# Row maxima lifted into the query operand by VectorE alone, and paired score units issued in alternating rounds

### What does this kernel compute?

```
x_norm = modulate(_ln(x), shift_a, scale_a)
q, k, v = split(x_norm @ W_qkv + b_qkv)              # 16 heads of 16 channels
attn_w = softmax(einsum('bhqd,bhkd->bhqk', q, k) * scale)
x = x + gate_a * (einsum('bhqk,bhkd->bqhd', attn_w, v) @ W_proj + b_proj)
q_c = _ln(x) @ W_qc + b_qc                            # the same over the 77 context tokens
k_c, v_c = split(_ln(context) @ W_kvc + b_kvc)
x = x + attention(q_c, k_c, v_c) @ W_cproj + b_cproj
x = x + gate_m * (gelu(modulate(_ln(x), shift_m, scale_m) @ W_mlp1 + b_mlp1) @ W_mlp2 + b_mlp2)
```

### What was edited?

Three things change. VectorE reads the turned maxima in PSUM and writes `lifted` itself, `maxima * unit + q`, one instruction for each of the two halves; the copies on ScalarE, the addition on GpSimd and their semaphore are gone. On TensorE a unit of `s` or `p` becomes a generator that yields after each round (a round has one matmul for each of the unit's two row groups), and two units that follow each other with no other TensorE stage between them and lie in opposite row groups are issued round by round in turn. `MERGE` and `PLACES` are new lists throughout, so the merged order of stages and the banks differ from the first lines on.

```diff
 MERGE = (
-    (0, 2), (1, 2), (2, 2), (3, 2), (2, 1), (1, 2), (2, 1), (3, 1), (0, 1), (3, 1), (0, 1), (1, 2), (3, 2), (2, 2), (0, 1), (3, 1),
...
+    (0, 2), (3, 2), (1, 2), (2, 2), (0, 1), (3, 1), (2, 2), (1, 1), (3, 1), (1, 1), (0, 1), (3, 2), (1, 2), (0, 2), (2, 1), (1, 4),
...
 PLACES = (
-    "012013201203102602460241260241026014214602642640126043640460462406340646032460360404260246023403460106450140625260523234"
...
+    "012031203412024026124012460230640246240362043406304620460264072472042040246240760246020423402643064067260435063206410234"
...
+ON_TENSOR = ("ln", "k", "q", "v", "maxT", "proj", "up", "down", "ctx_k", "ctx_v", "context", "gate_rows", "mods", "pv")
...
+def partners(order):
+
+    first, of = None, {}
+    for st in order:
+        if st[0] in ("s", "p"):
+            if first and row_half(first) != row_half(st):
+                of[first], first = st, None
+            else:
+                first = st
+        elif st[0] in ON_TENSOR:
+            first = None
+    return of
...
-            def lift(b, l, c, m):
-
-                s, to = b % SLOTS, lifted[b % SLOTS][m][:]
-                brought(pool, ("maxT", b, l, c, m))
-                g.tensor_tensor(to, to, q[s][:, m, :].unsqueeze(1).to_broadcast([P, 2, N]), ALU.add).then_inc(max_lifted[s], 1)
...
-            def max_apart_out(b, l, c, m):
-
-                s, key = b % SLOTS, ("maxT", b, l, c, m)
-                ps = one(full(act, key))
-                for h in range(2):
-                    last = a.activation(lifted[s][m][:, h, :], ps[:, 0:N], ACT.Copy, scale=unit[:, h:h + 1])
-                reads(last, key)
...
+            def lift(b, l, c, m):
+
+                s, key = b % SLOTS, ("maxT", b, l, c, m)
+                ps = one(full(dve, key))
+                for h in range(2):
+                    last = d.scalar_tensor_tensor(lifted[s][m][:, h, :], ps[:, 0:N], unit[:, h:h + 1], q[s][:, m, :], ALU.mult, ALU.add)
+                reads(last, key)
...
             def scores(b, l, c, m, u):
...
                         last = t_.matmul(ps[:, i, :], q[s][quarter(j), m, t * P:(t + 1) * P], k[s][quarter(j), m].rearrange("p a n -> p (a n)"),
                                          start=True, stop=True, tile_position=(32 * j, 0))
+                    fills(last, key)
+                    yield
                 else:
                     for t in range(NT):
                         for i in range(2):
...
-                fills(last, key)
+                        if t == NT - 1:
+                            fills(last, key)
+                        yield
...
             def weights(b, l, c, m, u):
...
-                    pe.wait_ge(max_lifted[s], nth(b, 8, (l * 2 + c) * 2 + m))
+                    brought(pe, ("maxT", b, l, c, m))
                 ps = two(free(pe, key))
                 for n in range(2):
                     for i in range(2):
...
-                fills(last, key)
+                    if n == 1:
+                        fills(last, key)
+                    yield
+
+            def unit_of(st):
+
+                return scores(*st[1:]) if st[0] == "s" else weights(*st[1:])
...
-                elif st[0] == "s":
-                    scores(*st[1:])
+                elif st[0] in ("s", "p"):
+                    if st in PARTNER:
+                        for _ in zip_longest(unit_of(st), unit_of(PARTNER[st])):
+                            pass
+                    elif st not in PARTNER.values():
+                        for _ in unit_of(st):
+                            pass
```

More of the change, by code:

```diff
@@ L1 @@
 from contextlib import ExitStack
+from itertools import zip_longest
 import numpy as np
@@ L160 @@
 PLACES = (
-    "012013201203102602460241260241026014214602642640126043640460462406340646032460360404260246023403460106450140625260523234"
-    "026701624023460246201426402342354205264014620454010420123204320120123232301201020430623042306204320642014620106241246142"
-    "064204562406204626026016204212614624623462024164206720462426416402645014602562602045064230461021321643146216402043602463"
-    "012306412604154213232304234024632010216420120462067426426016014267240461026043670430642602640124604206232604304600467012"
-    "406426742072402246014264204501264106420674570240672360426701426120312640236023452306306450146201501012320432063230120632"
-    "046704610642067601264064262406456042064602064065420430460460264026412612460462026430304630641260245042604267450264010462"
-    "40624026102460234630461230642643610245010101012301010101010"
+    "012031203412024026124012460230640246240362043406304620460264072472042040246240760246020423402643064067260435063206410234"
+    "620142601456204236402346012364206342063402640723042732640723012013010101230140142046164062146056245012640146012643063403"
+    "460264026145261462602464042601624064234624626412604520426426454620452601402642021640267012640123023460216430142612640234"
+    "601230641204210246014623406704236407601640230120124067420426024607420624042064267204624010421042612306240364046204602430"
+    "624064206240162452602416204520152340324062014265012304304620146126431214621260124617042145230142346016423012401230461064"
+    "106401460121260410462164126124601462026402602467204624204270462024164262462640214602026404261406242046101642360461260346"
+    "20432640724601760427064026501426061240120102301010232323232"
 )
+ON_TENSOR = ("ln", "k", "q", "v", "maxT", "proj", "up", "down", "ctx_k", "ctx_v", "context", "gate_rows", "mods", "pv")
 def row_half(st):
     return st[5] % 2
+def partners(order):
[9 more added lines that the diff above has]
+    return of
 class Places:
@@ L216, in assign @@
         name = st[0]
-        if name in ("ln", "k", "q", "v", "maxT", "proj", "up", "down", "ctx_k", "ctx_v", "context", "gate_rows", "mods"):
+        if name in ON_TENSOR and name != "pv":
             banks.give(st)
@@ L250 @@
 BANKS, PROBS, NMAX = assign(ORDER)
+PARTNER = partners(ORDER)
 def build(nc, ins, out):
@@ L347, in build @@
         kc_roped, kc_masked = slots("kc_roped"), slots("kc_masked")
-        halved, normed, max_lifted = slots("halved"), slots("normed"), slots("max_lifted")
+        halved, normed = slots("halved"), slots("normed")
         cond_load, cols_load, rows_load, first_mods, rest_mods, w_ln_load = (
@@ L580, in stage @@
                     add_bias(*st[1:])
-                elif st[0] == "maxT":
-                    lift(*st[1:])
                 elif st[0] == "k" and st[2] == 1:
@@ L708, in _ @@
                     kc_out(*st[1:])
-                elif st[0] == "maxT":
-                    max_apart_out(*st[1:])
                 elif st[0] == "p":
@@ L926, in stage @@
                     row_max(*st[1:])
+                elif st[0] == "maxT":
+                    lift(*st[1:])
                 elif st[0] == "mix":
@@ L1211, in _ @@
                     ctx_v(*st[1:])
-                elif st[0] == "s":
-                    scores(*st[1:])
+                elif st[0] in ("s", "p"):
[5 more added lines that the diff above has]
+                            pass
                 elif st[0] == "maxT":
                     max_t(*st[1:])
-                elif st[0] == "p":
-                    weights(*st[1:])
                 elif st[0] == "pv":
```

### What did one profiled run look like?

How to read it: one execution, slowest core, us unless ns; L and a number is a source line. 1 busy time by engine, 2 the same in 40 slices (tenths; PEclk the granted TensorE clock), 3 DMA queues, 4 the chain that set the end, 5 groups by cost and what they waited for, 6 DMA issues and landing times.

```text
span 846.1 us, 16271 instructions
## 1 busy us (share of the span) xinstructions
PE 812.1 (96%) x6505; PEld 589.5 (70%) x6505; DVE 607.2 (72%) x1167; ACT 441.8 (52%) x755; POOL 209.7 (25%) x249
## 2 busy tenths in 40 slices
PE   3999999999999999999999999999999999989998
PEld 3765578678867566677778666677777766665887
DVE  4587886775688899974853788976867788989700
ACT  1437744754345666577154657566432566557421
POOL 5111322332221213222120212323322221232300
PEclk9999997999999999999999999999999999999999
DMA  9720003000000000001000000000000000000000
GB/s 309 256 102 2 2 5 108 6 26 25 26 1 26 1 2 2 9 2 33 26 1 26 14 1 5 5 10 2 1 1 1 1 1 2 2 1 2 1 26 25
DMA packets 17233, 23.11 MB, mean 27 GB/s; under 512 B 4115, under 2 KB 13312, under 8 KB 17160
## 3 DMA queue, kind: packets, MB, share of 16 engines
q1 hardware_dynamic: 15624, 21.67, 7.7%
q10 hardware_dynamic: 1536, 0.41, 0.2%
HBM read 19.95 MB, written 2.13 MB: 26 GB/s over the span
## 4 chain that ended last, share of the span: by engine, by line
PE 80%; DVE 12%; issue 4%; ACT 2%; DMA 1%; POOL 1%; ACTq 1%; DVEq 0%; POOLq 0%
PE psum L994 21%; PE psum L1137 13%; PE psum L1092 10%; PE psum L1063 8%; PE psum L1116 7%; PE psum L1126 6%; PE psum L1003 3%; PE psum L986 3%; DVE hT L856 2%; DVE nmax L834 2%; PE psum L1069 2%; DVE hT L838 2%; PE psum L1078 2%; ACT probs L668 2%; PE psum L1144 2%
## 5 line engine op out<-in xcount | busy, mean ns | idle before, releaser
L668 ACT ACTIVATE probs<-psum 128x1024 f32<-128x1024 f32 (+1 forms) x192 | 188.0, 1021 | 106.6 <-PE psum L1092 105.9
L834 DVE TENSOR_REDUCE nmax<-psum 128x4 f32<-128x1024 f32 (+1 forms) x192 | 201.3, 1078 | 53.4 <-PE psum L1063 36.4
L994 PE MATMUL psum<-xT,w_up 128*128 128x256 f32 x512 | 117.8, 382 | 0.3 <-DVE vc L788 0.3
L1137 PE MATMUL psum<-w_down,hT 128*128 128x256 f32 x512 | 113.4, 380 | 0.4 <-DVE x L877 0.4
L994 PEld LDWEIGHTS psum<-xT,w_up 128*128 128x128 f32 x512 | 95.2, 190 | 19.1 <-issue 5.8
L1137 PEld LDWEIGHTS psum<-w_down,hT 128*128 128x128 f32 x512 | 96.6, 190 | 15.0 <-issue 1.4
L1063 PE MATMUL psum<-hT,q 32*128 32x512 f32 x512 | 102.6, 631 | 3.2 <-DVE hT L838 1.1
L685 ACT ACTIVATE hT<-psum,b_up 128x256 f32<-128x256 f32 x128 | 53.4, 471 | 88.8 <-PE psum L994 88.7
L571 POOL TENSOR_TENSOR xhat<-xhat,q 128x512 f32<-128x512 f32 x32 | 41.5, 1298 | 174.9 <-ACT xhat L655 174.9
L1116 PE MATMUL psum<-probs,v 128*32 128x256 f32 x1024 | 67.7, 385 | 1.2 <-ACT probs L668 1.1
L877 DVE TENSOR_TENSOR x<-psum,x 128x512 f32<-128x512 f32 x32 | 22.0, 687 | 64.3 <-PE psum L1137 53.5
(11 more groups left out here) (113 smaller groups left out, 1223.9 us busy)
## 6 DMA issues: line engine op xcount, KB each, us to landing
gates<-gates_dram SPq DMA_DIRECT2D x8, 512.0 KB, 3.7
x<-in_x SPq DMA_DIRECT2D x8, 256.0 KB, 4.9
w_up<-in_w_up SPq DMA_DIRECT2D x2, 1024.0 KB, 8.3
w_down<-in_w_down SPq DMA_DIRECT2D x2, 1024.0 KB, 10.8
out<-x SPq DMA_DIRECT2D x8, 256.0 KB, 2.1
w_qkv<-in_w_qkv SPq DMA_DIRECT2D x2, 768.0 KB, 8.4
probs<-in_w_mod SPq DMA_DIRECT2D x1, 1024.0 KB
w_kvc<-in_w_kvc SPq DMA_DIRECT2D x2, 512.0 KB, 10.5
```

The source lines that it names most:

```text
L668: reads(a.activation(probs[0:rows, buf, at:at + 2, :], two(full(act, key))[0:rows], ACT.Exp, scale=SCALE), key)
L834: reads(d.tensor_reduce(to, src, AX.X, ALU.max, negate=True), key)
L994: last = t_.matmul(ps[:, m * N:(m + 1) * N], w[:, kk, at + m * P:at + (m + 1) * P], xT[s][:, kk, :], start=(kk == 0), stop=(kk == KT - 1))
L1137: last = t_.matmul(ps[:, t * D:(t + 1) * D], hT[s][:, f, t * P:(t + 1) * P], w_down[l][:, f, :], start=(f == 0), stop=(f == FT - 1))
```

### What were the times without the change?

| | |
|---|---|
| time, median of 3 runs | 847.71 us (847.47 to 848.62) |
| profiled execution, its own time | 848.16 us |
| its span | 846.1 us |
| mean granted TensorE clock | 0.994 |
| chain that ended last, by engine | PE 80%, DVE 12%, issue 4%, ACT 2% |

### Faster or slower?

About level: a run takes 0.4% more time than it did.

The changed kernel takes 851.81 us (median of 20 runs, 850.14 to 852.60) against 848.09 us for the kernel before (20 runs, 845.02 to 850.81). The ratio is 1.004 with a 95% interval of 1.0031 to 1.005: slower by 0.4%, where 833 us were forecast. The profiled execution took 851.17 us.

What follows compares the result with a forecast made beforehand. The prediction took TensorE as the bound, busy for 812.1 of 846.1 us. It summed 847.7 - 20 (rounds) + 6 (longer waits on VectorE) to about 833 us, 8 times in 10 between 812 and 852.

Steps and rivals of the forecast that it cites:

- Rounds save about 20 us: On TensorE's second score product, rounds would shorten slow pairs: about 25 us of TensorE, 80% of it counted, about 20 us.
- The count: Pairs of second score product units that rounds could help: 192 units, 96 pairs if all had partners, 0.26 us each.
- VectorE's added work costs 6 us: The lift gives VectorE 61 us more, in one queue with the row maxima; longer TensorE waits there cost 6 us.
- The 475 ns for one instruction: Price of each VectorE lift instruction, taken from the same form and shape elsewhere: about 475 ns, 128 times, 61 us.
- The new order counts as neutral: The new order of stages was counted as neutral, with no term in the sum.
- ScalarE's and GpSimd's time is worth little: The lift takes 53 us off ScalarE and 83 off GpSimd; as neither is the limit, this was worth little.
- 858 us, if VectorE makes the row maxima late, the new order adds stalls and the units overlap already: Strongest way to the other side: for these reasons TensorE idles some 15 us more; chance of slower 0.20.

### Why was the prediction wrong?

**The main cause.** The change came out at 1.004 because it trades one schedule for an equal one: nothing in it shortens the work of TensorE, which bounds the kernel. The lift on VectorE alone cost 43 us (891.10 against 848.59 us); the new order of stages and banks took 39 of them back (852.45 us); the rounds did nothing that can be measured there (851.81 us with them). What the order mends is the wait for the lift, 25.1 us of TensorE's matmuls in the old order and 0.4 in the new. TensorE was idle for 34.0 us of the span before and for 33.4 us after.

**"Rounds save about 20 us": this step failed.** The prediction saw pairs of score units take 1.1 us at some places and 1.6 to 2.1 us at others, and read the longer times as row groups that didn't overlap. But in the kernel before, the matmuls of the second unit already start between those of the first, 0.2 us ahead of matmuls that stand earlier in the program: TensorE ran its row groups beside each other without being told. The long pairs held waits: the second unit of the pair of 1.62 us started when a shuffle on VectorE had ended, that of the pair of 2.09 us when ScalarE's copy of the turned maxima had, and in 24 of the 29 pairs over 1.2 us in the whole trace a semaphore that the pair waits for rose after it had begun. With the rounds alone the pairs that had taken 1.16, 1.62, 2.09 and 1.12 us took 1.15, 1.62, 2.09 and 1.10 us, 29 pairs were over 1.2 us as before, and the kernel took 1.0039 times as long (851.62 us). The rows could have told: the pairs of 1.1 us ran without rounds too, so that being issued whole was not what made a pair slow. The count was too high as well: of the 96 pairs of second units the rule of `partners` makes 57 in the old order and 60 in the new.

**"VectorE's added work costs 6 us": the term was right in kind and wrong in size by seven times in the old order.** The 475 ns for one instruction held (475 measured). What the sum left out is the PSUM bank of the turned maxima. ScalarE's copies had freed it 1.07 us after the transposes (median); with the lift in the same place of the old order VectorE freed it after 2.51 us, since long work of other stages stands ahead of it in VectorE's program. TensorE's matmuls then waited 25.1 us for the lift, 21.4 of them at lines that never read the lifted operand, and all but 0.1 of them before a stage whose bank held turned maxima just before. The waits for row maxima, for which the 6 us were meant, came to 1.3 us, against 1.2 in the kernel before. With the copies left on ScalarE and only the sum moved to VectorE the kernel took 860.04 us in place of 891.10, although the operand came no earlier: the late bank is most of the cost. Some 12 us are left with VectorE's added work; a part of the 31 us may be work too, since the sum is 10 to 16 us less of it than the lift. About half of the 43 us was idle TensorE (34.0 to 55.9 us) and half was TensorE at a lower clock (mean grant 0.972 against 0.994).

**"The new order counts as neutral": this failed too, and it hid the error before it.** In the old order the lift cost 43 us, in the new one with the old lift the kernel takes 875.79 us, 23 to 27 more than before, and only the two together come back to 852. So the parts can't be summed one by one: the worth of the order depends on when the bank comes free and on when the operand is ready. With the old lift in the new order TensorE waited 6.6 us for GpSimd's sum, the operand alone, and 5.4 us and more for ScalarE's copies. The prediction's 6 us for lift and order together was, by its net, nearly what was measured (4 us), but that is luck: two large terms cancel.

**"ScalarE's and GpSimd's time is worth little": this held against the kernel before.** They lost 39 and 83 us of work. The path from the turned maxima to the lifted operand fell from 2.91 to 1.70 us, and none of it came back as time against that kernel: before the change no matmul of TensorE waited for GpSimd's sum, and its weight loads did so three times, for 1.0 us. The new order does need the shorter path, as the 875.79 us without it show.

**"858 us, if VectorE makes the row maxima late, the new order adds stalls and the units overlap already": right in the direction and in the overlap, wrong in the rest.** Late was the bank of the turned maxima, not the row maxima; with the lift in place the new order takes stalls away; and TensorE's idle time did not grow by 15 us but stayed (34.0 and 33.4 us).

What stays open is the rest of 3 to 4 us. TensorE's busy time grew by 3.6 us at the same mean grant (0.994) without a single place to put it, and no run took that apart. Open too is why the rounds alone, in the old order, took 3 us more, of which some 2 us are left between runs at an equal grant.

### What carries over to other kernels?

Before an operation that empties a PSUM bank goes to another engine, look at what stands ahead of it in that engine's program, not only at what the instruction costs: the bank is held until then, and whoever is to fill it next waits, even when it doesn't need the result. Where the order of stages is tuned to when a bank comes free and an operand is ready, change both together and measure the move in both orders, since each may look 3 to 5% worse alone. And ahead of interleaving matmuls by hand, see in the timeline whether they interleave already.

### What did the runs show of the hardware that was not expected?

Matmuls in different row groups of TensorE start out of the order of the program: records of the later unit at 311.42 us, of the earlier one at 311.63 us, with no rounds in the program. From the first start to the start of what follows, undisturbed pairs of the second product mostly took 1.05 to 1.09 us without rounds and 1.03 to 1.08 us with them, so that ordering by hand is worth about 0.02 us a pair. And with short stalls of TensorE its busy time grew too: with the lift alone, 22 us more of idle time went with 21 us more of busy time, at a mean granted clock of 0.972 in place of 0.994. With the new order alone it was 10.8 us of idle and 12.8 us of busy time at 0.988, with the sum alone on VectorE 7.6 and 4.6 us at 0.992, so the factor is not a fixed one, and that the stalls are its cause is not shown.
